# An eight-core transformer megakernel: nine raw weight matrices get fixed landing places, seven of them loaded at the start

## What was changed

q3u, q3g and q3d are loaded by GpSimd's queue into `w37`, where their ternary form will stand; the selection then works in place. q5g and q5u are loaded into the halves of `kT`, q5d and q7g into `val`; wk and wv into the two halves of `stage`, all by SyncE's queue at the start, among the first six expert chunks. q7u and q7d follow in `stage` once keys and values are done. Keys and values wait until what lies in kT and val is used. The sums of the first three ternary matrices go to another PSUM bank (OP), so that `tot` 0 to 2 no longer wait for the scan's last step, and the first matmul of `wide` waits for mean 2. The tables T, SHIFT and the intervals, by which `interleave` orders each engine's work, have new values.

```diff
--- before.py
+++ after.py
@@ -50,21 +50,24 @@
 NU, NB = 5, 4
 ORDER1 = list(range(NCR, NC1)) + list(range(NCR))
 
-T = dict(s0=2.83, st=29.72, sx=44.06, h1=56.86, wb=70.85, s1=58.71, s2=101.18, s3=127.37, s4=143.28, sa=155.36, s5=194.17, s6=218.84, s7=246.87,
-         kp=99.95, vp=122.34, f6=144.6, t3=58.64, g7=(96.06, 140.94, 165.47), c7=187.86, r1=58.14)
-STATE, CHUNK, GROUP, PAIR = 0.67, 2.65, 2.46, 3.35
-
-SHIFT = {"sp.experts": 0.63, "pool.s1": -2.87, "pool.s2": -0.08, "pool.s4": 0.45, "pool.swiglu": 5.11,
-         "pool.s5": -6.68, "act.routing": 0.8, "act.wide": 0.55, "act.keys": 0.51, "act.values": 0.08,
-         "act.feature_attention": 0.81, "act.ternary": 0.02, "act.copy7": 26.91, "act.s1": -1.58, "act.s2": 0.18,
-         "act.swiglu": -0.21, "act.s4": -0.37, "act.attention": -0.68, "act.first_norm": -4.59, "act.s5": 23.91,
-         "pe.routing": -1.33, "pe.ternary": 0.2, "pe.s1": -1.17, "pe.swiglu": -0.39, "pe.attention": -0.07,
-         "pe.first_norm": -59.18, "dve.routing": 0.87, "dve.feature_attention": 0.17, "dve.ternary": 0.02,
-         "dve.group_ternary": 0.03, "dve.s2": -0.27, "dve.swiglu": 0.06, "dve.s4": -0.06, "dve.attention": -0.73,
-         "dve.first_norm": -29.46, "dve.weights2": 14.61}
-S2H, S2F = 15, 1
-KS, KN, GS = 1.6, 3, 1.13
-KP, VP, T3, G7, C7 = 2.89, 0.98, 5.69, 2.53, 4.02
+T = dict(s0=1.99, st=24.82, sx=36.07, h1=59.68, wb=74.12, s1=61.35, s2=130.78, s3=170.78, s4=184.91, sa=210.66, s5=256.2,
+         s6=302.64, s7=306.26, kp=130.1, vp=169.29, f6=187.4, t3=44.59, c7=239.93, r1=60.65, g7=(126.67, 184.35, 216.15))
+
+SHIFT = {"sp.experts": 4.8, "pool.s1": -0.26, "pool.s2": -0.06, "pool.s4": 1.49, "pool.swiglu": 5.54, "pool.s5": -6.05,
+         "act.routing": 0.23, "act.wide": -0.3, "act.keys": -1.9, "act.values": -0.3, "act.feature_attention": 2.32,
+         "act.ternary": 0.11, "act.copy7": 25.75, "act.s1": -0.95, "act.s2": -1.14, "act.swiglu": -0.13, "act.s4": 1.25,
+         "act.attention": -1.93, "act.first_norm": -5.68, "act.s5": 19.57, "pe.routing": -0.56, "pe.ternary": -0.43,
+         "pe.s1": -1.3, "pe.swiglu": -0.02, "pe.attention": 1.05, "pe.first_norm": -59.59, "dve.routing": 0.35,
+         "dve.feature_attention": 0.08, "dve.ternary": -0.68, "dve.group_ternary": -0.04, "dve.s2": -0.3, "dve.swiglu": 0.43,
+         "dve.s4": -0.05, "dve.attention": 0.44, "dve.first_norm": -32.09, "dve.weights2": 17.44, "pool.group_ternary": 0.24,
+         "pool.s0": 3.36, "pool.keys": -0.26, "pool.s6": 1.57, "act.group_ternary": 0.4, "act.s0": -4.1, "act.s6": 4.03,
+         "pe.group_ternary": 0.51, "pe.s5": -2.39, "pe.s0": -0.68, "pe.keys": 0.85, "pe.wide": -0.75, "pe.s2": 0.5,
+         "pe.values": -0.14, "pe.feature_attention": -0.11, "pe.s4": 0.62, "pe.s6": -9.8, "dve.s5": -7.24, "dve.s0": -2.15,
+         "dve.keys": 0.73, "dve.s1": -0.69, "dve.s6": -3.8, "sp.raw": 1.57, "pool.h1": -0.98, "dve.sequence": -0.25}
+STATE, CHUNK, GROUP, PAIR = 0.05, 2.61, 2.36, 3.35
+S2H, S2F = 15.17, 0.91
+KS, KN, GS = 1.66, 2.83, 1.34
+KP, VP, T3, G7, C7 = 2.95, 0.97, 5.62, 2.69, 5.27
 
 
 class Order:
@@ -173,7 +176,7 @@
 
         ringT = sb("ringT", [P, NT, SLOT])
         stage = sb("stage", [P, 2, W2])
-        lnw = stage[:, 1, 0:F]
+        lnw = stage[:, 0, 0:F]
         ring_flat = ringT[:, :, :].rearrange("p a b -> p (a b)")
         wo = ring_flat[:, 0:NH * D]
         kn, e0 = cut(ring_flat, 0, 2, 512)
@@ -282,10 +285,14 @@
         YB = W1
         KB, KTB = [SC, PT], OP
         TB = [Z0, AR]
+        TOT = [OP, SC]
         SCB, PTB = [SC, W0], [PT, W1]
 
         TERN, TERN7 = ["q3u", "q3g", "q3d", "q5g", "q5u", "q5d"], ["q7g", "q7u", "q7d"]
-        RAW = TERN + ["q7g", "wk", "wv", "q7u", "q7d"]
+        EARLY = dict(q3u=f32(w37[:, 0, :]), q3g=f32(w37[:, 1, :]), q3d=f32(w37[:, 2, :]),
+                     q5g=kT[:, 0:8, :].rearrange("p h t -> p (h t)"), q5u=kT[:, 8:16, :].rearrange("p h t -> p (h t)"),
+                     q5d=val[:, 0, :], q7g=val[:, 1, :])
+        STAGE = dict(wk=0, wv=1, q7u=0, q7d=1)
         FIRST = [(xT[:, :, :], "x"), (cxT[:, :], "cxT"), (inw[:, :], "inw"), (evec[:, :, :], "evec")]
         SMALL = [(xdt[:, :, :], "xdt"), (dtw[:, :], "dtw"), (xw[:, :, :, :], "xw"), (gates[:, :], "gates"), (wr[:, :, :], "wr"),
                  (gqk[:, 0:2], "gqk"), (w6[:, :, :], "w6"), (b6[:, :], "b6"), (own[:, :], "own")]
@@ -293,30 +300,14 @@
 
         def staged(eng, name):
 
-            n = RAW.index(name)
-            eng.wait_ge(dma_sem(f"stage{n % 2}"), 16 * (n // 2 + 1))
+            if name in EARLY:
+                eng.wait_ge(dma_sem(f"raw_{name}"), 16)
+            else:
+                eng.wait_ge(dma_sem(f"stage{STAGE[name]}"), 32 if name in ("q7u", "q7d") else 16)
             return raw_slot(name)
 
         def raw_slot(name):
-            return stage[:, RAW.index(name) % 2, :]
-
-        def raw_free(eng, name):
-
-            if name == "wk":
-                eng.wait_ge(*at("kp.pe", "k", 7))
-            elif name == "wv":
-                eng.wait_ge(*at("vp.pe", "v", 7))
-            elif name in TERN:
-                eng.wait_ge(*at("t3.dve", "used", TERN.index(name), 1))
-            else:
-                eng.wait_ge(*at("g7.act", "wb", TERN7.index(name)))
-
-        def t_free(name):
-            if name == "wk":
-                return tp_kp(7) + 1
-            if name == "wv":
-                return tp_vp(7) + 1
-            return tp_t3(TERN.index(name)) + 5.2 if name in TERN else tp_g7(TERN7.index(name)) + 1
+            return EARLY[name] if name in EARLY else stage[:, STAGE[name], :]
 
         def one_hot(i):
 
@@ -345,25 +336,38 @@
             for dst, src in SMALL:
                 sp.dma_start(dst, a[src]).then_inc(dma_sem("small"), 16)
 
+            def early(*names):
+                for name in names:
+                    sp.dma_start(EARLY[name], a[name]).then_inc(dma_sem(f"raw_{name}"), 16)
+
+            def first_experts(*slots):
+                for j in slots:
+                    sp.dma_start(ringT[:, j, :], a["w1"][j]).then_inc(dma_sem(f"ringT{j}"), 16)
+
+            first_experts(0, 1, 2)
+            for dst, src in ((fwT, "fwT"), (fw, "fw"), (cx, "cx")):
+                sp.dma_start(dst[:, :, :], a[src]).then_inc(dma_sem("quant"), 16)
+            early("q5g", "q5u")
+            first_experts(3, 4, 5)
+            early("q5d", "q7g")
+            for name in ("wk", "wv"):
+                sp.dma_start(stage[:, STAGE[name], :], a[name]).then_inc(dma_sem(f"stage{STAGE[name]}"), 16)
+
             def raw():
-                for n, src in enumerate(RAW):
-                    yield t_free(RAW[n - 2]) if n >= 2 else -0.5
-                    if n >= 2:
-                        raw_free(sp, RAW[n - 2])
-                    sp.dma_start(stage[:, n % 2, :], a[src]).then_inc(dma_sem(f"stage{n % 2}"), 16)
+                yield tp_kp(7) + 1
+                sp.wait_ge(*at("kp.pe", "k", 7))
+                sp.dma_start(stage[:, 0, :], a["q7u"]).then_inc(dma_sem("stage0"), 16)
+                yield tp_vp(7) + 1
+                sp.wait_ge(*at("vp.pe", "v", 7))
+                sp.dma_start(stage[:, 1, :], a["q7d"]).then_inc(dma_sem("stage1"), 16)
 
             def experts():
-                for j in range(NC1):
-                    yield -1 if j < NT else t_s1(j - NT) + 3.9
-                    if j >= NT:
-
-                        sp.wait_ge(*at("s1.pe", "dn", j - NT))
+                for j in range(NT, NC1):
+                    yield t_s1(j - NT) + 3.9
+                    sp.wait_ge(*at("s1.pe", "dn", j - NT))
                     sp.dma_start(ringT[:, j % NT, :], a["w1"][j]).then_inc(dma_sem(f"ringT{j % NT}"), 16)
 
             def later():
-                yield 0
-                for dst, src in ((fwT, "fwT"), (fw, "fw"), (cx, "cx")):
-                    sp.dma_start(dst[:, :, :], a[src]).then_inc(dma_sem("quant"), 16)
                 yield T["h1"] + 5
 
                 sp.wait_ge(*at("sx.pe", "tr"))
@@ -377,7 +381,7 @@
                 sp.dma_start(wo, a["wo"]).then_inc(dma_sem("wo"), 16)
                 yield tp_g7(1) + 1.5
 
-                raw_free(sp, "q7u")
+                sp.wait_ge(*at("g7.act", "wb", 1))
                 sp.dma_start(lnw, a["lnw"]).then_inc(dma_sem("lnw"), 16)
 
             interleave("sp", raw(), experts(), later())
@@ -397,6 +401,8 @@
             pool.wait_ge(*at(K, "xpad"))
             g.affine_select(out=ident[:, :], in_=ident[:, :], compare_op=ALU.not_equal, fill=1.0, base=0,
                             pattern=[[-1, P]], channel_multiplier=1).then_inc(*sig(K, "ident"))
+            for n, name in enumerate(TERN[0:3]):
+                g.dma_start(w37[:, n, :], a[name]).then_inc(dma_sem(f"raw_{name}"), 16)
             g.memset(ones[:, :], 1.0).then_inc(*sig(K, "ones"))
             g.memset(w3[:, :, :], 0.0).then_inc(*sig(K, "z31"))
             g.memset(blockmean[:, :], 1.0 / 64).then_inc(*sig(K, "z4"))
@@ -597,6 +603,7 @@
```

(14 more changed lines are left out.)

## The computation

```python
x = x + tanh(g_xattn[0]) * _L0_xattn_ref(ctx, _layernorm(x), ...)      # selective scan, 16 states
x = x + tanh(g_ffn[0]) * _L0_ffn_ref(_layernorm(x), ...)               # 8 experts, top 2, and a shared one
x = x + tanh(g_xattn[1]) * _L1_xattn_ref(_layernorm(x), fside, ctx)    # int8 linears
x = x + tanh(g_ffn[1]) * _L1_ffn_ref(_layernorm(x), W_up, W_gate, W_down)
x = x + tanh(g_xattn[2]) * _L2_xattn_ref(_layernorm(x), ctx, Wq, Wk, Wv, Wo, gq, gk)
x = x + tanh(g_ffn[2]) * _L2_ffn_ref(_layernorm(x), w_gate, w_up, w_down, ln_weight)
x = x + tanh(g_xattn[3]) * _L3_xattn_ref(_layernorm(x), ctx, Wq, bq, Wk, bk)
x = x + tanh(g_ffn[3]) * _L3_ffn_ref(_layernorm(x), w_gate_up, w_proj)

def ternary_quant(w):                    # L1: q3u, q3g, q3d; L2 the same in form: q5g, q5u, q5d
    scale = jnp.mean(jnp.abs(w)) + EPS
    q = jnp.clip(jnp.round(w / scale), -1.0, 1.0) * scale
    return w + jax.lax.stop_gradient(q - w)
# L3 (q7g, q7u, q7d): in bf16, the scale by groups of 64 values
```

## The kernel as it stood

| | |
|---|---|
| median of 3 runs | 295.38 us (293.3, 295.38, 296.45) |
| profiled execution: span of its slowest core, core 1 | 293.7 us |
| spans of all cores | 286.2 to 293.7 us |
| core 1 busy | PE 196.8, DVE 189.9, ACT 145.2, POOL 112.2 us |
| stage loads `stage<-in_q...` | 1,024 KB each, 4.8 to 10.2 us from issue to landing |
| scan's last DVE step to first expert matmul | 55.2 to 64.3 us |
| expert stage on PE | 64.3 to 122.0 us |

### Its profile

How to read it: one execution, slowest core, us unless ns; L and a number is a source line. 1 busy time by engine, 2 the same in 40 slices (tenths; PEclk the granted TensorE clock), 3 DMA queues, 4 the chain that set the end, 5 groups by cost and what they waited for, 6 DMA issues and landing times.

```text
span 293.7 us, 2767 instructions; the slowest of 8 cores (286.2 to 293.7 us)
## 1 busy us (share of the span) xinstructions
PE 196.8 (67%) x823; PEld 134.1 (46%) x823; DVE 189.9 (65%) x410; ACT 145.2 (49%) x275; POOL 112.2 (38%) x121
## 2 busy tenths in 40 slices
PE   1282877649879889743456697698497878334494
PEld 1040322138657668410234336497376657212293
DVE  3747899752965654699966835667565883475234
ACT  7256587624867565830223464932369234751032
POOL 3204587100013101279872300099923895040000
PEclk9997599987998959996667999999777986855558
DMA  5994000015674864700000404005400000000000
GB/s 118 216 315 171 0 2 0 0 42 245 161 196 144 300 203 144 254 31 0 0 0 1 145 0 143 1 2 174 185 0 0 0 0 2 1 0 1 0 0 18
DMA packets 6366, 23.62 MB, mean 80 GB/s; under 512 B 1608, under 2 KB 2384, under 8 KB 4688
## 3 DMA queue, kind: packets, MB, share of 16 engines
q1 hardware_dynamic: 6352, 23.45, 25.0%
HBM read 23.32 MB, written 0.13 MB: 80 GB/s over the span
## 4 chain that ended last, share of the span: by engine, by line
DVE 35%; PE 22%; issue 15%; ACT 11%; POOL 8%; DMA 7%; SPq 1%; POOLq 0%; ACTq 0%; DVEq 0%
PE bk L844 20%; DVE ssm L1452 4%; DMA stage<-in_q5u 3%; DMA stage<-in_q3d 3%; DVE ssm L1457 3%; ACT ar L786 2%; DVE ar L1703 2%; DVE ar L1619 1%; DVE tmpb L1349 1%; DMA evec<-in_evec 1%; DVE tmpb L1346 1%; DVE ssk L1358 1%; POOL lnbuf L419 1%; POOL tmpb L518 1%; POOL tmpb L521 1%
## 5 line engine op out<-in xcount | busy, mean ns | idle before, releaser
L844 PE MATMUL bk<-hAT,ringT 128*128 128x256 f32 x112 | 32.3, 442 | 0.7 <-ACT hAT L682 0.7
L451 POOL TENSOR_TENSOR ar<-t,ar 128x256 f32<-128x256 f32 x11 | 8.9, 814 | 49.6 <-DVE t L1477 25.5
L844 PE MATMUL bk<-ringT,ar 128*128 128x256 f32 x88 | 26.2, 430 | 1.7 <-POOL ar L451 1.7
L844 PEld LDWEIGHTS bk<-hAT,ringT 128*128 128x128 f32 x112 | 24.8, 227 | 5.4 <-ACT hAT L682 1.0
L437 POOL TENSOR_TENSOR ssm<-ssm 128x512 f32<-128x512 f32 x16 | 20.1, 1267 | 18.3 <-ACT ssm L677 18.3
L419 POOL TENSOR_TENSOR lnbuf<-lnbuf,mhalf 128x1 f32<-128x1 f32 (+1 forms) x8 | 4.9, 606 | 52.3 <-DVE lnbuf L1285 52.2
L1452 DVE TENSOR_TENSOR_SCAN ssm<-bk,ssm 128x512 f32<-128x512 f32 x16 | 19.4, 1216 | 2.9 <-POOL ssm L437 2.9
L844 PE MATMUL bk<-ssm,ident 128*128 128x512 f32 x34 | 19.7, 674 | 1.6 <-DVE ssm L1457 1.6
L515 POOL TENSOR_TENSOR tmpb<-tmpb 128x512 bf16<-128x512 bf16 x12 | 14.4, 1197 | 16.3 <-ACT tmpb L575 10.3
L844 PEld LDWEIGHTS bk<-ringT,ar 128*128 128x128 f32 x88 | 18.1, 218 | 4.6 <-POOL ar L451 2.2
L844 PE MATMUL bk<-stage,cxT 128*128 128x512 f32 x32 | 18.7, 690 | 1.2 <-DMA stage<-in_wk 0.8
(11 more groups left out here) (304 smaller groups left out, 519.5 us busy)
## 6 DMA issues: line engine op xcount, KB each, us to landing
ringT<-in_w SPq DMA_DIRECT2D x14, 384.0 KB, 7.2
ssm<-in_wq SPq DMA_DIRECT2D x1, 2048.0 KB, 9.0
ringT<-in_wo SPq DMA_DIRECT2D x1, 2048.0 KB, 9.4
stage<-in_q3u SPq DMA_DIRECT2D x1, 1024.0 KB, 7.1
stage<-in_q3g SPq DMA_DIRECT2D x1, 1024.0 KB, 10.2
stage<-in_q3d SPq DMA_DIRECT2D x1, 1024.0 KB, 7.7
stage<-in_q5g SPq DMA_DIRECT2D x1, 1024.0 KB, 7.8
stage<-in_q5u SPq DMA_DIRECT2D x1, 1024.0 KB, 8.5
```

What stands on the lines that cost most here:

```text
L451: g.tensor_tensor(ac[:, p % 3, :], t2[:, p % 3, :], wb[:, c, :], ALU.mult).then_inc(*sig("s1.pool", "act", p))
L844: return t_.matmul(dst, lhsT, rhs, start=start, stop=stop, skip_group_check=True)
```

## On the chip

The edit cost 3.3% of the run time.

| | before | after |
|---|---|---|
| time, median of 4 runs each | 294.88 us | 304.67 us (304.23 to 305.03) |
| ratio after to before | | 1.033, 95% interval 1.029 to 1.038 |
| span of the slowest core, profiled | 293.7 us (core 1) | 303.1 us (core 3) |
| spans of all cores | 286.2 to 293.7 us | 301.0 to 303.1 us |
| core shown: busy PE, DVE, ACT, POOL | 196.8, 189.9, 145.2, 112.2 us | 193.5, 186.3, 146.6, 112.8 us |

What follows compares the result with a forecast made beforehand. The expert stage was taken as bound by PE, busy 51.1 of 57.7 us, with loads costing at most 6.6. Sum: 295.4 + 11 - 4 + 1 - 1, about 302 us, between 296 and 308.

Steps and rivals of the forecast that it cites:

- The order ahead of the experts: From the scan to the copy hAT: ternary work of ACT behind the norm brings hAT near 74.5 instead of 63.6, eleven later.
- The start: Kernel start: 3 MB more from the second queue compete with evec and the small tables, one us later.
- The experts: Expert stage: half the matrices done, none waits for a load; about 53 to 54 us instead of 57.7, four less.
- Behind the experts: After the expert stage: order nearly the same, and wk and q7g being present is worth under 1 us.
- The way to the other side: Experts and attention: full clock makes PE's 51.1 us 44, attention gives 2; time 292; chance 0.10 for faster by over 1%.

## Looking back

### Why the prediction had the direction and the total, and three of its terms the wrong size

The kernel was forecast at 302 us (296 to 308) and took 304.67. The main cause of the loss is two costs of about the same size, each shown by taking it away alone. GpSimd's three loads of 1 MB at 1.8 us hold back the small tables at the start: with them issued only after those tables had landed, the kernel took 297.85 us, 6.8 less. And the new order puts ternary work of ACT and PE ahead of the copy for which the experts wait: with that work behind the copy again it took 298.30 us, 6.4 less. With both put right it took 291.27 us. The other new entries of the order tables are a third, smaller cost, and the new landing places are a gain: with the order tables of before and the three loads late, the kernel took 287.15 us, 7.1 less than the kernel before beside it (294.29) and 4.1 less than the 291.27.

That these steps lead from 294.29 to 304.67 is no check, since each is a difference of two of these times. The check is that each cost comes out alike wherever it is taken away: the start 6.8, 7.0 with the ternary work behind the copy, 6.6 with the old order, and 7.0 when it is added to the kernel before; the ternary work 6.4, and 6.6 with the late loads; the other entries 4.1, and 4.6 with the early loads.

The total came near the measured one in part by luck. On the slowest core, from the kernel before to the changed one, the start cost 6.6 us, the stretch from there to the copy 11.4, the experts gave back 12.0, and what follows them cost 3.4, together 9.4. The forecast had 1, 11, 4 and a gain of 1: three errors of 5.6, 8.0 and 4.4 us, the middle one with the opposite sign, so that with 0.4 at the order only 2.4 us of error are left in the total.

**The order ahead of the experts: right.** The prediction read ACT's program out of the tables and forecast that the copy hAT comes 11 us later, because Sign 0, Abs 1, Sign 1 and Abs 2 stand ahead of it and wait for a mean that DVE makes only behind the layer norm. Measured from the scan's first step to the copy: 46.9 us instead of 36.2, 10.7 more. ACT stood idle for 5.91 us until the first threshold, and the copy came at 81.64 us, 11 us after its transposes. With the ternary work moved behind the copy the stretch was 36.2 again.

**The start, put at 1 us: it was 6.2.** The step that failed was to take 3 MB of extra loads as a mild disturbance of a start whose DMA share was 0.71 already; the 1 us had no working behind it. The first matmul on a small table moved from 13.6 to 19.8 us. `own`, 1 KB and the last issued of the nine small tables, was issued at 8.20 us, and the wait for the nine ended at 20.07. On the slowest core 3.65 of the 6.6 us come already with evec, for which the wait ended at 9.81 us instead of 6.16. The 3 MB added to the kernel before, with nothing else changed but one wait for them that comes later, moved the same matmul to 20.0 us and cost 7.0 us in all. Two effects are in the trace. SyncE's own issues became slower (`wr` 1.17 us instead of 0.43), so `own` was issued at 8.20 instead of 6.40. And what was issued landed late: over the first 14 us the DMA engines of the slowest core moved 234 GB/s instead of 167, which is 3.3 MB against 2.3. That is 1 MB more, where the new loads are 3 MB and all issued by 4.1 us. How much of the delay each effect makes is not shown.

The Trainium skill says of this, in DMA: Bandwidth & Descriptors, section Issuing engines are not separate DMA queues, that loads started by different engines run on the same 16 DMA engines and interleave. By that rule a second queue is no second path, and the trace agrees: between 14 and 20 us, where both kernels keep the engines full, the cores moved 302 to 323 GB/s with the second queue and 290 to 308 without.

**The experts, put at 4 us less: it was 7.0 less on the median core, 12 on the slowest.** The step that failed was that missing raw weights cost the stage at most PE's idle of 6.6 us, and that PE's 51.1 busy us would stay. Busy time itself changed with the clock. With the new landing places and the old order the stage took 48.5 us instead of 53.8; on core 0 PE was idle 3.0 us less, and busy 3.9 us less for the same matmuls, at a granted clock of 0.96 instead of 0.90 (the upper of the two levels, 2.4 GHz, for more of the stage). The new tables gave 1.7 us of that back, 50.2, and with ternary work ahead of the copy the stage was 46.8. So putting that work ahead delays the copy by 10.7 us, saves 3.4 us of the stage, and costs 6.4 us of the kernel's time.

Why the clock was higher is settled in part. It is not the later start: with the 3 MB added to the kernel before, the experts began as late and still took 53.8 us. It is not the lighter traffic alone: the new places also halved that, from 213 to 111 GB/s on core 0, but in the kernel before the core with the most traffic had the highest clock (it moved the same bytes in a shorter stage). That is core 5, whose whole stage this is (columns: busy us of PE, PEld, DVE, ACT and POOL, then clock, DMA share, GB/s):

```profile
64.60:113.77 49.17, 44.65 (x213) 36.72 (x213) 32.44 (x84) 37.05 (x64) 8.92 (x11) 0.97 0.73 234
```

With the 3 MB added, too, the core with the most traffic, 233 GB/s, had a clock of 0.97. What stood ahead of a fall of the clock was a wait of PE. On core 1 of the kernel before, ACT waited 2.75 us for the raw matrix q5u and PE then 2.58 us for its Abs, and the clock was 0.52; on core 2 PE waited 2.06 us for an Abs at 106 us, and from 108 to 112 us the clock was 0.50; on core 5 the longest such wait was 1.23 us, and the clock stayed at 1.00. The wait and the 4 us around or behind it, core 1 and then core 5:

```profile
104.25 1.01 PE L844 MATMUL bk<-wsum,ones 128*128 128x1 f32 x4 [2.58 <-ACT tmpb L553]
104.00:108.00 4.00, 3.75 (x11) 3.21 (x12) 2.22 (x5) 2.65 (x5) 0.72 (x1) 0.52 0.81 294
```

```profile
104.90 0.61 PE L844 MATMUL bk<-wsum,ones 128*128 128x1 f32 x4 [1.23 <-ACT tmpb L553]
104.00:108.00 4.00, 3.10 (x16) 2.82 (x17) 1.98 (x5) 3.19 (x5) 0.97 (x2) 1.00 0.79 264
```

So on core 1 a late raw matrix is paid for twice, by the wait and by the slower matmuls behind it. No run takes these waits away and leaves the rest, so that they account for the whole 3.9 us is argued and not shown.

**Behind the experts, put at "nearly the same order" and 1 us less: it was 2.1 more on the median core, 3.4 on the slowest.** The step that failed was to take the order there as unchanged. The new tables shift work from s2 into s3. s2 became 3.9 us shorter and s3 4.9 longer, and with the old tables and the new places both were as before, 51.7 and 13.8 us. The matmuls of values show what moved. Core 0 before, from 171 us, where s2 had just ended, then after, from 174 us, where it ended at 174.75:

```profile
L844 PE MATMUL bk<-stage,cxT x5: 592/592/688, 170.7 to 172.5; 128*128 128x512 f32 x5
```

```profile
L854 PE MATMUL bk<-stage,cxT x16: 592/593/1061, 175.3 to 184.0; 128*128 128x512 f32 x16
```

Before, five pieces were left and ended ahead of s3's first product at 174.8. After it all sixteen stand ahead of s3's work or among it, on the same engine, and s3's first product comes at 182.25. No run moves these pieces alone, so what they cost by themselves is not shown.

**The way to the other side** was named as a full clock in a dense expert stage, brought by PE's idle ahead of it, with the experts ending at 120 us, 2 us less in attention, and a time of 292. The clock did rise, to 0.96, and the stage took 45.4 us on the slowest core. PE's longer idle did not bring it: with the new places and the old order, where the copy is not delayed, the clock was 0.94 to 0.96 too. With the start put right the last addition of the experts on the slowest core began at 121.1 us instead of 122.1, but from there to the end it was 175.1 us instead of 171.7, and the kernel took 297.85. So it was the start, and 3.4 us more behind the experts where 2 less were assumed, that kept the time from 292.

### What to carry to other kernels

A bulk load on a second queue competes with the small loads for which the first instructions wait, here 23 KB of evec and 351 KB of small tables: issue it behind their landing, even where its own queue is free, since here that was worth 6.6 to 7.0 us, and no later stretch became longer by over 0.5 us. When a new landing place allows earlier work, look at which in-order engine takes it and what stands behind it there; work that waits for a result behind a norm should not stand ahead of the copy that the next stage needs, which cost 6.4 to 6.6 us here. And time a change of buffers with the old order first: here the places alone, with the three loads late, were a gain of 7.1 us, and the tables that came with them took 10.7.

### What was not expected of the hardware

Beside 3 MB on another queue, the last of nine small tables, 1 KB, was issued at 8.20 us and the wait for the nine ended 11.9 us later, and SyncE's issues became slower, up to 1.17 us for one of 0.43. PE's busy time for the same 213 matmuls of the expert stage fell from 48.5 to 44.6 us when the raw weights already lay in SBUF, with the granted clock at 0.96 instead of 0.90. And the core that moved the most in that stage, 234 GB/s, had the highest clock of the eight, 0.97, while a core whose PE had waited 2.58 us for one late raw matrix had 0.52 in the next 4 us.
